# Gated cross-attention and mixture-of-experts block on eight cores: keys projected per head, scores over 64 dimensions with two key chunks on the two halves of TensorE

## Chip, cores and metric

One Trainium2 chip (trn2), eight cores. Each core computes one batch element by itself; no core waits for another. The metric is the device time in microseconds of the slowest core.

## What is computed

For each of 8 batch elements, x is 256 x 128 and the context 1601 x 128 (fp32):

```
h  = layernorm(x)
q  = (h Wq + bq) / 8        k = ctx Wk + bk       v = ctx Wv + bv      16 heads of 64
x1 = x + tanh(g0) * ((concat_h softmax(q_h k_h^T) v_h) Wo + bo)
x2 = x1 + tanh(g1) * (expert_shared(h2) + sum over the best 2 of 7 experts of weight * expert(h2)),  h2 = layernorm(x1)
expert(h) = (silu(h Wg) * (h Wu)) Wd,  128 -> 352 -> 128
```

TensorE's products are made of fp32 numbers split into a high part (fp32r) and the remainder: hi*hi + lo*hi + hi*lo, three matmuls for one product ("split3"). So what comes out of PSUM is mostly evacuated twice: ScalarE copies the high part, VectorE subtracts it from the bank to give the low part, and with that the bank is free.

## The kernel before, in words

**Scores through a product with Wk.** Keys are never made. For a pair of heads `queries_pair` makes q (QO bank, 256 columns), and for each head `queries` multiplies it with Wk transposed, contraction over that head's 64 rows, which gives q Wk^T, 128 x 256. Scores of head n, query tile qt (two tiles of 128) are then that times the transposed context `ctxT`, contraction over all 128 dimensions, in four chunks of keys (512, 290, 512, 288 columns), one bank each of S (`score_chunk`, 3 matmuls a chunk). The term q.bk, the same for all keys of a row, is no part of these scores; it is computed apart (`G`, `q_dot_bk`, `c_sum`) and enters only the exponential's shift (`exp_shift`).

**PSUM.** S: 4 banks (one query tile's scores), T: 2 banks in turn (transposes), PV: 1 (weighted values), QO: 1 (queries, values, projection). `bank_order` lists the users of T and QO in order; `bank_for` and `qo_for` wait until the user two (T) or one (QO) places back has been evacuated.

**A head on each engine.** Every engine runs a sequence written out by hand, in order; semaphores join them.
- TensorE (loop at line 1229): four score chunks of tile 0 with transposes of the preceding head's probabilities between them (`transpose_probs`, groups 0 to 6; four 128 x 128 tiles each, group 6 the ragged last key), values for later heads (`values`, two tickets in most heads), weighted values of head n-1, projection of head n-2; tile 1 in the same way. Chunks 0 and 2 of a tile wait for the exponential that read banks 0 and 1, or 2 and 3, of the tile ahead.
- ScalarE (loop at line 559): exponentials in two parts (802 and 799 elements, each with an accumulator read), high parts of transposed probabilities (`probs_hi`), of queries, copies of values (`copy_v`) and of the attention output (`copy_o`).
- VectorE (loop at line 820): maximum of every chunk (`chunk_maximum`), row maximum, shift, low parts (`probs_lo`, `qA_lo`, `qp_lo`), denominators, `accumulate` of the projection into x1.
- GpSimd (lines 366 to 466): splits Wq, Wv; then the staged values; and the experts' weights (`split_expert`). Expert 0 goes to `w_first`, 1 and 2 to `w_spare`, a tile of their own, and 3 to 7 to `w_over`, which lies over attention tiles. Expert 3 waits for the last query pair and last values, expert 4 for the last query (line 451), expert 5 for the last scores (line 454). For experts 6 and 7 ScalarE makes the high part. Between 6 and 7 GpSimd computes the inverse deviation of the second layernorm (line 457, L358 in the profile).
- SyncE: loads. x, then ctx in four groups with bv, bk and Wv between them; weights; from line 316 the experts, two raw buffers, each load behind the split that frees its buffer.

After the last projection TensorE fills with `keep_warm(24)`, then come layernorm 2 and eight experts in turn.

```
def score_chunk(n, qt, c):        # before, L1136
    if c % 2 == 0 and u:
        pe.wait_ge(exp_done, 2 * (u - 1) + c // 2 + 1)
    split3(S[:, c, 0:w], lambda s: qT[:, n % 2, s, qt*P:(qt+1)*P], lambda m: ctxT[:, m, at:at + w], ...)
```

Of the kernel before, what the change touches and what calls it, by code (L numbers as in the profile page):

```python
# [11 lines left out]
P = 128  # L32
# [7 lines left out]

QT = SQ // P
# [5 lines left out]
HALF = SKE // 2 + SKE // 2 % 2  # L47
CHUNKS = [(0, BANK, BANK), (BANK, HALF - BANK, HALF - BANK),
          (HALF, BANK, BANK), (HALF + BANK, SKE - HALF - BANK, SK - HALF - BANK)]
# [4 lines left out]
WKT_GROUPS = [(0, 1), (1, 3), (4, 4)]  # L54
C_HEADS = [(0, 2), (2, H)]
# [3 lines left out]
SPARE = 2  # L59
OVER = NE - 1 - SPARE  # L60
# [4 lines left out]
LAST_OF = (3, 4, 2, 6)  # L65
DRAIN = {2: 0, 5: 1, 6: 3}
WARM_UP = 12
FILL = (3, 3, 0, 3)
# [14 lines left out]

def bank_order():

    t = [("wkT", 0), "xnT", "bias", ("ctx", 0), ("ctx", 1), ("ctx", 2), ("ctx", 3), ("wkT", 1)]
    qo = [("qp", 0)]
    for n in range(H):
        if n == 2:
            qo.append("c")  # L90
        if n >= 1:
            t += [("P", n - 1, g) for g in (3, 4, 5, 2, 6)]
            qo += [("V", *x) for x in v_tickets(n - 1)[1]]
        t += [("P", n, g) for g in (0, 1)]
        if n == 1:
            t.append(("wkT", 2))
        if n == 0:
            qo.append(("V", 0, 1))
        if n == 1:
            qo += [("V", 0, 5), ("V", 0, 6)]  # L100
        if n >= 2:
            qo.append(("o", n - 2))
        qo += [("V", *x) for x in v_tickets(n)[0]]
        if n + 1 < H:
            qo.append(("qA", n + 1))
        if n % 2 == 0 and n // 2 + 1 < NP:
            qo.append(("qp", n // 2 + 1))
        if n == 3:
            qo.append("crow")
# [29 lines left out]
def build(nc, x, ctx, g_xattn, g_ffn, Wq, bq, Wk, bk, Wv, bv, Wo, bo,  # L139
# [9 lines left out]
    def sem(name):  # L149
# [24 lines left out]
    w_spare = sb("w_spare", [P, SPARE, 2, WCOLS], F32R)  # L174
# [4 lines left out]
    bvw, qbk = wv_raw[:, :].rearrange("p (j d) -> p j d", d=D), wq_raw  # L179
# [17 lines left out]
    cmax = sb("cmax", [P, 2, 4], F32, attn_only)  # L197
    nmax, shift = sb("nmax", [P, 2], F32, attn_only), sb("shift", [P, 2], F32, attn_only)
    den = sb("den", [P, 2, QT, 2], F32, attn_only)
# [3 lines left out]
    sb("over_pad", [P, 6 * H * DH + 2 * SKE + 6 * SQ - OVER * 2 * WCOLS], F32, ffn_late)  # L203
# [16 lines left out]
    bk0_loaded, bk_loaded = sem("bk0_loaded"), sem("bk_loaded")  # L220
# [7 lines left out]
    wq_split, wv_split, wr_split, pool_step = sem("wq_split"), sem("wv_split"), sem("wr_split"), sem("pool_step")  # L228
    g_mult, g_step, c_step = sem("g_mult"), sem("g_step"), sem("c_step")
    qa0_full, qa0_hi, qa0_lo = sem("qa0_full"), sem("qa0_hi"), sem("qa0_lo")  # L230
    c0_full, c0_free = sem("c0_full"), sem("c0_free")
# [4 lines left out]
    scores, chunk_max, neg_max, max_ready, exp_done = (  # L236
        sem(n) for n in ("scores", "chunk_max", "neg_max", "max_ready", "exp_done"))
# [9 lines left out]
    xv = x.rearrange("(t p) d -> p t d", p=P)  # L247
    ov = out.rearrange("(t p) d -> p t d", p=P)
# [3 lines left out]
    bk_rows = bk.rearrange("h f -> (h f)").rearrange("(a n) -> a n", a=1)  # L252
    bk_all = probs[:, 2, 0:H * DH]
    WLOADS = 5 * 16

    def expert(e):
        return w_first if e == 0 else w_spare[:, e - 1] if e <= SPARE else w_over[:, e - 1 - SPARE]

# [19 lines left out]
    def _(sp):  # L278
        def load_ctx(g):
            t0, m = CTX_GROUPS[g]  # L280
            if g < 3:
                sp.dma_start(ctx_raw[:, t0:t0 + m, :], ctx[t0 * P:(t0 + m) * P, :].rearrange("(t p) d -> p t d", p=P)
# [13 lines left out]
        load_ctx(0)  # L296
        for a in range(2):
            sp.dma_start(brow[2 * NP:2 * NP + H, a * DH:(a + 1) * DH], bv).then_inc(bias_loaded, 16)
        sp.dma_start(bk_all[:, PAIR0], bk_rows[:, PAIR0].to_broadcast([P, P])).then_inc(bk0_loaded, 16)
        load_ctx(1)  # L300
        sp.dma_start(wv_raw[:, QUAD0], flat(Wv)[:, QUAD0]).then_inc(wv0_loaded, 16)
        load_ctx(2)
        load_ctx(3)
        sp.dma_start(wq_raw[:, REST], flat(Wq)[:, REST]).then_inc(wq_loaded, 16)
        sp.dma_start(bk_all[:, REST], bk_rows[:, REST].to_broadcast([P, H * DH - P])).then_inc(bk_loaded, 16)
        for i, g in enumerate((g_xattn, g_ffn)):
            sp.dma_start(g_raw[:, i:i + 1], g.rearrange("(a n) -> a n", a=1).to_broadcast([P, 1])).then_inc(g_loaded, 16)
        sp.dma_start(wk_raw[:, REST], flat(Wk)[:, REST]).then_inc(wk_loaded, 16)
        sp.dma_start(wv_raw[:, QUAD_REST], flat(Wv)[:, QUAD_REST]).then_inc(wv_loaded, 16)
# [1090 lines left out]
```

## Time and profile before

| | us |
|---|---|
| median of 3 runs (268.1 to 269.39) | 269.1 |
| the profiled execution: time | 268.7 |
| its span, first to last instruction, slowest core | 266.9 |
| TensorE matmul busy | 254.0 (95%) |
| VectorE busy | 207.6 (78%) |
| ScalarE busy | 175.0 (66%) |
| GpSimd busy | 108.2 (41%) |
| spans of the eight cores | 262.7 to 266.9 |

The profile is of the slowest core. "Idle before" in a row is the time for which that engine had nothing to run ahead of it, followed by what ended the wait. Times of one instruction overlap with those of the next on the same engine by some 0.1 us, so what an operation occupies is read from one start to the next. PE is TensorE, PEld its weight loads, DVE VectorE, ACT ScalarE, POOL GpSimd.

### The profile page before, as it was taken

The numbers are of one execution on the slowest core, as the hardware profiler recorded it, in microseconds if no ns is written. First come the engines' busy times: TensorE is split into PE (matmuls) and PEld (weight loads), VectorE is DVE, ScalarE is ACT, GpSimd is POOL, SyncE is SP. The second block draws the span as 40 slices with busy tenths as digits, with TensorE's granted clock in tenths as the row PEclk, the third lists the DMA queues.
The fourth block names the chain that finished last, engine by engine and source line by source line (L and its number), as shares of the span: only waits on it lengthen the run. The fifth ranks groups of instructions, "written<-read, shape, count | busy, mean of one in ns | idle before, by whom it ended". The sixth has DMA issues, their size and how long they took to land.

```text
span 266.9 us, 5248 instructions; the slowest of 8 cores (262.7 to 266.9 us)
## 1 busy us (share of the span) xinstructions
PE 254.0 (95%) x1835; PEld 233.6 (88%) x1835; DVE 207.6 (78%) x520; ACT 175.0 (66%) x368; POOL 108.2 (41%) x118
## 2 busy tenths in 40 slices
PE   5799999999999999999999999999998999889995
PEld 4588789999999999999999999999986888889994
DVE  2357998878887988787879887878779799539975
ACT  2225776777677667776777777777775767446763
POOL 4179871333333545151518060615194427440000
PEclk9959999999999999999999999999999999999999
DMA  4696000000140020000000200000004020200000
GB/s 92 186 240 100 2 2 4 0 0 2 25 139 0 4 81 0 2 1 2 0 2 0 82 2 0 2 0 4 0 19 145 2 81 2 81 2 0 4 1 20
DMA packets 11657, 8.91 MB, mean 33 GB/s; under 512 B 1566, under 2 KB 11120, under 8 KB 11632
## 3 DMA queue, kind: packets, MB, share of 16 engines
q1 hardware_dynamic: 11312, 8.44, 12.3%
q8 instruction: 15, 0.25, 0.3%
q10 hardware_dynamic: 320, 0.14, 0.2%
q14 instruction: 10, 0.08, 0.1%
HBM read 8.45 MB, written 0.13 MB: 32 GB/s over the span
## 4 chain that ended last, share of the span: by engine, by line
PE 81%; DVE 7%; DMA 4%; ACT 3%; issue 1%; POOL 1%; SPq 1%; DVEq 0%; POOLq 0%
PE S L1039 25%; PE PV L1184 16%; PE T L1161 16%; PE QO L1039 9%; PE S L1320 4%; DMA ctx_raw<-in_ctx 4%; PE QO L1194 2%; DVE cmax L754 2%; PE T L1320 2%; PE PV L1352 2%; ACT probs L538 1%; DVE probsT L750 1%; PE QO L1352 1%; POOL w_over L413 1%; DVE dsum L772 1%
## 5 line engine op out<-in xcount | busy, mean ns | idle before, releaser
L1039 PE MATMUL S<-ctxT,qT 128*128 128x512 f32 (+2 forms) x384 | 90.5, 365 | 0.6 <-ACT probs L538 0.6
L524 ACT ACTIVATE probsT<-T 128x512 fp32r<-128x512 f32 x94 | 56.4, 601 | 44.2 <-PE T L1161 44.1
L754 DVE TENSOR_REDUCE cmax<-S 128x1 f32<-128x512 f32 (+2 forms) x128 | 70.2, 568 | 17.3 <-PE S L1039 15.7
L1039 PEld LDWEIGHTS S<-ctxT,qT 128*128 128x128 f32 x384 | 63.1, 194 | 7.2 <-ACT probs L538 0.8
L1161 PE MATMUL T<-ident,probs 128*128 128x128 f32 (+1 forms) x406 | 63.2, 275 | 2.2 <-DVE probsT L750 1.9
L425 POOL TENSOR_TENSOR vs<-vstage,ones 128x512 fp32r<-128x512 f32 (+1 forms) x24 | 23.2, 968 | 97.0 <-ACT vstage L500 97.0
L750 DVE TENSOR_TENSOR probsT<-T,probsT 128x512 fp32r<-128x512 f32 x94 | 62.3, 679 | 0.0
L538 ACT ACTIVATE probs<-S,shift 128x802 f32<-128x802 f32 x64 | 59.0, 929 | 0.5 <-DVE shift L768 0.2
L1184 PE MATMUL PV<-probsT,vs 128*128 128x256 f32 (+1 forms) x416 | 57.0, 284 | 0.1
L1161 PEld LDWEIGHTS T<-ident,probs 128*128 128x128 f32 (+1 forms) x406 | 48.5, 140 | 9.6 <-DVE probsT L750 2.6
L1184 PEld LDWEIGHTS PV<-probsT,vs 128*128 128x128 f32 (+1 forms) x416 | 51.4, 188 | 0.6 <-issue 0.3
L427 POOL TENSOR_TENSOR vs<-vstage,vs 128x512 fp32r<-128x512 f32 (+1 forms) x24 | 28.6, 1191 | 1.9
L1039 PE MATMUL QO<-wv_s,ctxT 128*128 128x256 f32 (+1 forms) x138 | 22.2, 294 | 0.0
L1039 PEld LDWEIGHTS QO<-wv_s,ctxT 128*128 128x128 f32 (+1 forms) x138 | 17.6, 184 | 0.0
L500 ACT ACTIVATE vstage<-QO 128x512 f32<-128x512 f32 (+1 forms) x24 | 13.5, 563 | 4.0 <-PE QO L1039 2.9
L789 DVE SCALAR_TENSOR_TENSOR x<-QO,rden,x 128x128 f32<-128x128 f32 x32 | 9.7, 345 | 5.5 <-PE QO L1194 5.4
L538 ACT ACTIVATION_READ_ACCUMULATOR probs<-S,shift 128x1 f32 x64 | 13.1, 205 | 0.0
L413 POOL TENSOR_TENSOR w_over<-w_raw,w_over 128x960 fp32r<-128x960 f32 x5 | 11.2, 2245 | 3.5 <-ACT w_over L609 2.5
L1194 PE MATMUL QO<-wo,o_sb 128*128 128x128 f32 x64 | 10.1, 281 | 0.7 <-ACT o_sb L543 0.7
L410 POOL TENSOR_TENSOR w_over<-w_raw,ones 128x960 fp32r<-128x960 f32 x3 | 5.4, 1785 | 12.8 <-PE QO L1039 6.9
L694 DVE SCALAR_TENSOR_TENSOR qp<-QO,bcol,qp 128x256 fp32r<-128x256 f32 x8 | 3.9, 483 | 7.7 <-ACT qp L483 7.7
L1205 PE MATMUL S<-ident 128*128 128x128 f32 x45 | 8.1, 343 | 1.7 <-POOL ident L335 1.7
(182 smaller groups left out, 308.9 us busy)
## 6 DMA issues: line engine op xcount, KB each, us to landing
w_raw<-in_L_ffn_routed_gate SPq DMA_DIRECT2D x7, 176.0 KB, 2.3
w_raw<-in_L_ffn_routed_up SPq DMA_DIRECT2D x7, 176.0 KB, 2.4
wo<-in_L_xattn_Wo SPq DMA_DIRECT2D x2, 512.0 KB, 11.9
w_raw<-in_L_ffn_routed_down SPq DMA_DIRECT2D x14, 64.0 KB, 2.2
ctx_raw<-in_ctx SPq DMA_DIRECT2D x3, 256.0 KB, 8.7
wq_raw<-in_L_xattn_Wq SPq DMA_DIRECT2D x1, 448.0 KB, 10.0
probs<-in_L_xattn_bk SPq DMA_DIRECT2D x1, 448.0 KB, 10.8
wk_raw<-in_L_xattn_Wk SPq DMA_DIRECT2D x1, 448.0 KB, 8.3
```

The source lines that it names most:

```text
L413: pool.tensor_tensor(w[:, 1, full], w_raw[:, k, full], w[:, 0, full].bitcast(F32), ALU.subtract)
L425: pool.tensor_tensor(part(0), raw, ones[0:n, 0:1].unsqueeze(2).to_broadcast([n, m * QH, DH]), ALU.mult).then_inc(v_step, 1)
L427: pool.tensor_tensor(part(1), raw, part(0).bitcast(F32), ALU.subtract).then_inc(v_split, 1)
L524: act.activation(probsT[:, n % 2, 0, kt:kt + 4, qt * P:(qt + 1) * P], bank.rearrange("p (m q) -> p m q", m=4), ACT.Copy).then_inc(signal, 1)
L538: act.activation(probs[:, u % 3, at:at + w], S[:, 2 * part:2 * part + 2, :].rearrange("p c n -> p (c n)")[:, 0:w], ACT.Exp, bias=shift[:, ...
L750: dve.tensor_tensor(part(1), bank.rearrange("p (m q) -> p m q", m=4), part(0).bitcast(F32), ALU.subtract).then_inc(signal, 1)
L754: dve.tensor_reduce(cmax[:, qt, c:c + 1], S[:, c, 0:CHUNKS[c][2]], AX.X, ALU.max).then_inc(chunk_max, 1)
L1039: last = pe.matmul(o, stationary(s), moving(m), start=start and i == 0, stop=stop and i == 2)
L1161: last = pe.transpose(bank[0:w, i * P:(i + 1) * P], probs[:, (2 * n + qt) % 3, kt * P:kt * P + w], ident[:, :])
L1184: last = pe.matmul(PV[:, 0:SQ], vs[0:w, q % 2, kt, a, :, :].rearrange("p s f -> p (s f)"), probsT[0:w, n % 2, s, kt, :], start=(kt == 0 an ...
L1194: last = pe.matmul(QO[:, t * D:(t + 1) * D], o_sb[:, n % 2, t * P:(t + 1) * P], wo2[:, n, :], start=True, stop=True)
L1320: last = pe.matmul(o[0:n, :], expert(e)[:, s, part * HID + at:part * HID + at + n], xnT[:, m, :], start=(i == 0), stop=(i == 2))
```

## The change

- Keys are made: `keys` projects a block of keys, one chunk (now 402, 402, 400, 398 columns) for a window of two adjacent heads, 128 columns of Wk, and adds bk at the evacuation (`key_hi`, `key_lo`). Two blocks a head (three matmuls of 402 columns each), five slots `kk`. Even chunks have windows of heads (2i, 2i+1), odd chunks of (2i-1, 2i), so the two chunks of a pair have the current head in different halves of the partitions.
- `score` contracts 64 rows. For each of three passes it issues the chunk of the one half and then that of the other, into two banks: twelve matmuls for a query tile, in one block. It waits for all exponentials of the tile ahead, and at tile 0 for the latest key block.
- Wk transposed, q Wk^T, q.bk and its parts are gone, and with them the shift. Queries are made once a head for a window of two heads.
- The exponential has three parts (804, 400, 397), the maxima three instructions (804 in one, 400, 397).
- Scores are no longer between other work; the sequences of TensorE, ScalarE and VectorE are rewritten.
- `w_spare` is gone (`kk`, `wk_s` take space); experts 1 to 7 go to `w_over`, experts 1 to 4 wait for the last query and the last key block.
- x, ctx and the output are laid out with adjacent rows in one partition (the order of keys doesn't matter to the result); bk isn't broadcast any more; the biases come as rows into the probabilities' tile, cleared by GpSimd first, and go through one transpose into `S`.

```diff
 V_GROUPS = ...
-SPARE = 2
-OVER = NE - 1 - SPARE
+OVER = NE - 1
-LAST_OF = (3, 4, 2, 6)
-DRAIN = {2: 0, 5: 1, 6: 3}
+LAST_OF = (3, 4, 5, 6)
+DRAIN = {5: 0, 6: 1}
+CHUNKS = [(0, 402, 402), (402, 402, 402), (804, 400, 400), (1204, SKE - 1204, SK - 1204)]
+PARTS = [(0, 804), (804, 400), (1204, SK - 1204)]
+def key_blocks(n):
+    return [(0, 0), (1, -1), (2, 0), (3, -1)] if n < 0 else [(1, n + 1), (3, n + 1)] if n % 2 == 0 else [(0, n + 1), (2, n + 1)]
+def keys_ready(n):
+    made = [(m, i) for m in range(-1, H - 1) for i, (c, j) in enumerate(key_blocks(m)) if j == key_window(n, c)]
+    return 1 + max(T_AT[("K", m, i)] for m, i in made)
...
 SyncE
-        load_ctx(0)
+        for g in range(4):
+            load_ctx(g)
+        sp.dma_start(wv_raw[:, QUAD0], ...)
+        sp.wait_ge(bias_room, 1)
         for a in range(2):
             sp.dma_start(brow[...bv...]).then_inc(bias_loaded, 16)
...
 GpSimd
-            if q == 2:
-                split_expert(1)
-        split_expert(2)
-        pool.wait_ge(qo_full, max(QO_AT[("V", H // QH - 1, len(V_GROUPS) - 1)], QO_AT[("qp", NP - 1)]) + 1)
-        split_expert(3)
-        pool.wait_ge(qo_full, QO_AT[("qA", H - 1)] + 1)
-        split_expert(4)
+        pool.wait_ge(qo_full, QO_AT[("q", H - 1)] + 1)
+        pool.wait_ge(t_full, T_AT[("K", H - 2, 1)] + 1)
+        for e in range(1, 5):
+            split_expert(e)
         pool.wait_ge(scores, 8 * H)
         split_expert(5)
...
 TensorE
+        def keys(n, i):
+            c, j = key_blocks(n)[i]
+            split3(bank[:, 0:w], lambda s: window(wk_s, s, j), lambda m: ctxT[:, m, at:at + w]).then_inc(t_full, 1)
+        def score(n, qt):
+            if qt == 0:
+                pe.wait_ge(qo_free, freed(("q", n)))
+                pe.wait_ge(t_free, keys_ready(n))
+            if u:
+                pe.wait_ge(exp_done, 3 * u)
+            for pair in ((0, 1), (2, 3)):
+                for i, (s, m) in enumerate(SCORE_PASSES):
+                    for c in pair:
+                        w, half = CHUNKS[c][1], (c + n) % 2
+                        rows = slice(half * DH, (half + 1) * DH)
+                        last = pe.matmul(S[:, c, 0:w], qT[rows, (n + 1 - half) % 3, s, qt * P:(qt + 1) * P],
+                                         kk[rows, SLOT_OF[(c, key_window(n, c))], m, 0:w], start=(i == 0), stop=(i == 2))
```

The new sequences of a head (n >= 2; hi and lo are the copies of ScalarE and the residuals of VectorE, P(n,g) a group of transposed probabilities):

```
TensorE: score(n,0), P(n-1,3), P(n-1,4), weighted values(n-2; 2, 3), P(n-1,5), values, weighted values(n-1,0), P(n-1,6), keys(n,0),
         score(n,1), P(n,0), P(n,1), queries(n+1), weighted values(n-1,1), P(n,2), project(n-2), keys(n,1), values
ScalarE: hi P(n-1,3), P(n-1,4); exp(n,0) part 0; copy_o(n-2); hi P(n-1,5); exp(n,0) parts 1, 2; copy_v; hi P(n-1,6); key_hi(n,0);
         hi P(n,0), P(n,1); q_hi(n+1); exp(n,1) parts 0, 1, 2; hi P(n,2); key_hi(n,1); copy_v
VectorE: maximum(n,0); lo P(n-1,3); den_sum; lo P(n-1,4); reciprocal; lo P(n-1,5); gate; lo P(n-1,6); key_lo(n,0);
         maximum(n,1); lo P(n,0), P(n,1); q_lo(n+1); accumulate(n-2); lo P(n,2); key_lo(n,1)
```

## Rows read from the trace of the kernel before

**Rows 1.** Chain that ended last, in order of time: start us, us, what.
```profile
44.24 0.71 PE S L1039 x3
...
212.98 0.70 PE S L1039 x3
```

**Rows 2.** Busy time by stretch: PE, PEld, DVE, ACT, POOL (instructions), PEclk, DMA, GB/s.
```profile
44.24:212.98 168.74, 167.41 (x1225) 154.34 (x1225) 137.99 (x336) 119.71 (x248) 68.26 (x64) 1.00 0.07 21
```

**Rows 3.** Timeline of TensorE in head 7 (start us, us, engine, line, operation).
```profile
109.96 0.86 PE L1039 MATMUL S<-ctxT,qT 128*128 128x512 f32 x3
110.67 0.60 PE L1161 MATMUL T<-ident,probs 128*128 128x128 f32 x4
111.02 1.36 PE L1039 MATMUL S<-ctxT,qT 128*128 128x290 f32 x6
112.22 0.60 PE L1161 MATMUL T<-ident,probs 128*128 128x128 f32 x4
...
113.41 0.95 PE L1039 MATMUL QO<-wv_s,ctxT 128*128 128x256 f32 x6
114.20 1.10 PE L1184 MATMUL PV<-probsT,vs 128*128 128x256 f32 x8
115.14 0.65 PE L1194 MATMUL QO<-wo,o_sb 128*128 128x128 f32 x4
...
119.74 0.61 PE L1039 MATMUL QO<-qp,wkT 64*128 64x256 f32 x3
120.29 0.66 PE L1161 MATMUL T<-ident,probs 128*128 128x128 f32 x4
```

**Rows 4.** Timeline of ScalarE in head 7.
```profile
112.85 0.60 ACT L524 ACTIVATE probsT<-T 128x512 fp32r<-128x512 f32 x1 [0.95 <-PE T L1161]
113.34 0.38 ACT L543 ACTIVATE o_sb<-PV 128x256 f32<-128x256 f32 x1
...
114.89 0.93 ACT L538 ACTIVATE probs<-S,shift 128x802 f32<-128x802 f32 x1
...
115.80 0.93 ACT L538 ACTIVATE probs<-S,shift 128x799 f32<-128x799 f32 x1
```

**Rows 5.** Timeline of VectorE in heads 7 and 8.
```profile
113.77 0.16 DVE L758 TENSOR_REDUCE nmax<-cmax 128x1 f32<-128x4 f32 x1
...
115.82 0.61 DVE L789 SCALAR_TENSOR_TENSOR x<-QO,rden,x 128x128 f32<-128x128 f32 x2 [0.33 <-PE QO L1194]
...
121.15 1.28 DVE L750 TENSOR_TENSOR probsT<-T,probsT 128x512 fp32r<-128x512 f32 x2
```

**Rows 6.** Groups by shape, whole span (xcount, busy us, mean ns, idle before).
```profile
L754 DVE TENSOR_REDUCE cmax<-S 128x1 f32<-128x512 f32 x64 | 43.9, 687 | 16.2 <-PE S L1039 15.6
L754 DVE TENSOR_REDUCE cmax<-S 128x1 f32<-128x290 f32 x32 | 14.5, 453 | 1.0
L694 DVE SCALAR_TENSOR_TENSOR qp<-QO,bcol,qp 128x256 fp32r<-128x256 f32 x8 | 3.9, 483 | 7.7 <-ACT qp L483 7.7
L483 ACT ACTIVATE qp<-QO,bcol 128x256 fp32r<-128x256 f32 x8 | 3.8, 479 | 5.1 <-PE QO L1039 5.1
```

**Rows 7.** Timeline of GpSimd from 221 us on.
```profile
221.28 1.79 POOL L410 TENSOR_TENSOR w_over<-w_raw,ones 128x960 fp32r<-128x960 f32 x1 [5.96 <-PE S L1039]
...
225.76 0.47 POOL L414 TENSOR_TENSOR w_over<-w_raw,w_over 96x128 fp32r<-96x128 f32 x1
228.74 2.24 POOL L413 TENSOR_TENSOR w_over<-w_raw,w_over 128x960 fp32r<-128x960 f32 x1 [2.52 <-ACT w_over L609]
...
233.18 0.70 POOL L358 TENSOR_TENSOR rstd<-var_eps,power 128x2 f32<-128x2 f32 x1 [1.78 <-DVE var_eps L668]
```

**Rows 8.** Waits, whole span: engine, tile, releaser, us in total, times, longest.
```profile
PEld QO L1039 <- issue: 2.5, 15, 0.2
```

**Rows 9.** Busy time by stretch, columns as in rows 2.
```profile
13.00:17.00 4.00, 3.53 (x16) 2.94 (x15) 2.47 (x5) 1.58 (x3) 2.29 (x5) 0.63 0.94 295
```

More of the change, by code:

```diff
@@ L330, in _ @@
     def _(pool):
+        pool.memset(brow, 0.0).then_inc(bias_room, 1)
         pool.memset(ident[:, :], 0.0).then_inc(consts, 1)
@@ L351, in two_parts, with split_weight @@
             pool.tensor_tensor(lo, raw, hi.bitcast(F32), ALU.subtract).then_inc(done, 1)
[L353 to L354 removed]
+        def split_weight(parts, raw, cols, done, pad=0):
+            to = slice(pad + cols.start, pad + cols.stop)
+            two_parts(parts[:, 0, to], parts[:, 1, to], raw[:, cols], ones[:, 0:1].to_broadcast([P, cols.stop - cols.start]), done)
         def inverse_deviation(n):
@@ L387, in _ @@
             rows, heads = slice(a * DH, (a + 1) * DH), slice(a * H // 2, (a + 1) * H // 2)
-            cols = slice(2 * NP + heads.start, 2 * NP + heads.stop)
+            cols = slice(BV + heads.start, BV + heads.stop)
             steps[0] += 1
@@ L1054, in qo_for @@
                 pe.wait_ge(v_staged, staged)
-        def transpose_wk(i):
-            bank = bank_for(("wkT", i))
-            pe.wait_ge(wk_loaded if i else wk0_loaded, 16)
-            j0, m = WKT_GROUPS[i]
-            for j in range(m):
-                last = pe.transpose(bank[:, j * P:(j + 1) * P], wk_raw[:, (j0 + j) * P:(j0 + j + 1) * P], ident[:, :])
-            last.then_inc(t_full, 1)
         def transpose_ctx(g):
@@ L1090, in q_dot_bk, with queries @@
-        def q_dot_bk(i):
-            if i:
-                qo_for("c")
-            bank = QO if i else PV
-            if i == 0:
-                pe.wait_ge(qa0_lo, 1)
-            h0, h1 = C_HEADS[i]
-            w = h1 - h0
-            pe.wait_ge(g_step, 3 * i + 3)
-            pe.wait_ge(t_free, T_AT["bias"] + 1)
-            for t in range(QT):
-                at = 2 * w * t
-                pe.matmul(bank[:, at:at + 2 * w], xnT[:, 0, t * P:(t + 1) * P], G_s[:, :, h0:h1], start=True, stop=False)
-                pe.matmul(bank[:, at:at + w], xnT[:, 1, t * P:(t + 1) * P], G_s[:, 0, h0:h1], start=False, stop=False)
-                last = pe.matmul(bank[:, at:at + w], ones[:, :], cprod[:, h0:h1], start=False, stop=True)
-            last.then_inc(qo_full if i else c0_full, 1)
+        def queries(j):
+            qo_for(("q", j))
+            pe.wait_ge(wq_split, 1 if j <= 0 else 2 if j <= 2 else 3)
+            ready = {0: (t_hi, T_AT["xnT"] + 1), 2: (t_free, T_AT["xnT"] + 1)} if j < 0 else {}
+            split3(QO[:, 0:SQ], lambda s: window(wq_s, s, j), lambda m: xnT[:, m, :], ready=ready).then_inc(qo_full, 1)
@@ L1155, in transpose_probs @@
             tiles = key_tiles(g)
-            part = 0 if g in (0, 3) else 1
-            u = 2 * n + tiles[-1][0]
-            pe.wait_ge(exp_done, 2 * u + part + 1)
+            qt, kt = tiles[-1]
+            keys_in = min((kt + 1) * P, SK)
+            pe.wait_ge(exp_done, 3 * (2 * n + qt) + 1 + next(i for i, (at, w) in enumerate(PARTS) if keys_in <= at + w))
             for i, (qt, kt) in enumerate(tiles):
@@ L1167, in weighted_values @@
             t0, m = CTX_GROUPS[g]
-            last = 5 if n == H - 1 and g == 2 else LAST_OF[g]
+            last = LAST_OF[g]
             if drains(n, last):
```

570 lines of the change are left out of this document (242 added, 328 removed).

## Prediction, written before the changed kernel was run

> **What bounds the kernel now.** I read the chain that ended last and found it almost all TensorE, then took two of its pieces as milestones: the first score matmuls of head 2 and of head 15 [rows 1]. Between them lie thirteen heads in 168.7 us, 12.98 us a head. The busy times of that stretch [rows 2] say which engine sets this pace: TensorE is busy for 167.4 of 168.7 us, VectorE for 138.0, ScalarE for 119.7. So TensorE's stream bounds the heads, VectorE has 2.4 us of room in each head and ScalarE 3.8 us. The timeline of TensorE gives the pieces of a head [rows 3]; the timelines of ScalarE and VectorE and the groups by shape give what an operation occupies there [rows 4 to 6]. Last, GpSimd's timeline from 221 us on [rows 7] shows how the attention hands over to the feed-forward part.
>
> **What TensorE gains.** All costs are start to next start. Today nine score matmuls with 3,942 columns take 0.71 + 1.20 = 1.91 us [rows 3], so the 4,806 columns of one query tile take 2.33 us, a head 4.66. Afterwards a query tile is six pairs of 402 columns with 64 rows each. Both of a pair have different rows and different banks, and I take it that they run side by side. A slot then costs about 0.20 us (0.71 / 3 for 512 columns, scaled, with its fixed part); bounds are 0.20 (fully side by side) and 0.40 (one after the other). The trace has 64-row matmuls only singly: the three query matmuls take 0.55 us where three full ones take 0.39 (six in 0.79), and TensorE's weight load sat idle 15 times, 0.17 us each, ahead of them for nothing that the profile shows [rows 3, 8]. I read this as the cost of entering the 64-row form and charge 0.2 us at either end of each score block. A head then costs: scores 2 x (1.2 + 0.4) = 3.2 instead of 4.66; queries 0.39 instead of 0.55 + 0.17 + half of 0.39 = 0.9; new key blocks, six full matmuls of 402 columns, 1.2. TensorE's work falls by 0.8 us a head, from 12.98 to about 12.2. The Trainium skill (TensorE: Matmul & The Clock Gate, Part 3, Measured speedup) has four row tiles at 3.07 times, not 4; an estimate from it for two tiles is 1.53 times, a slot of 0.26. By that the forecast would be some 5 us later; the sum does not use it.
>
> **What the others are given.** ScalarE: the exponential is cut in three parts instead of two. One part of 802 elements occupies 0.91 us with its accumulator read [rows 4]; 400 elements cost, by the slope of about 0.83 ns an element (0.60 and 0.38 us for 512 and 256) [rows 4], 0.58. So 2.07 us a query tile instead of 1.82. Two key copies a head are new: 0.48 us for 256 elements with a bias [rows 6], so 0.60 for 402 (0.50 occupied). ScalarE gains 1.3 us a head, well inside its room. VectorE: the maximum of 512 elements takes 0.687 us, of 290 0.453 [rows 6], 1.05 ns an element; 804 in one instruction 0.99 (0.91 occupied), 400 0.57 (0.49). Three replace four, and the shift is gone: 0.3 us less a tile. Two key residuals of 0.64 us come. Net 0.5 us a head. By load alone nobody exceeds TensorE's 12.2.
>
> **But order, not load.** Engines work in order, so I walk one head, 0 being the start of its first score block. The first pair of chunks is visible at 0.70. VectorE: maxima to 1.61, 2.10, 2.67, row maximum to 2.87 (0.16 with 0.04 before it) [rows 5]. ScalarE: first exponential 2.90 to 3.81, copy of o to 4.15, a copy of transposed probabilities (0.49 [rows 4]) to 4.64, parts two and three to 5.79. TensorE needs 6.6 to reach the second score block (transposes 0.35 a group, values 0.79, weighted values 0.94 per eight matmuls [rows 3], keys 0.6). It waits for little. Next, ScalarE has V's copy 0.49, the ragged transpose 0.28 and the first key copy 0.60: 7.16. VectorE's key residual stands **ahead of the second tile's maxima**: 7.75. From there maxima, row maximum and exponentials again, 4.3 us: 12.05. Now the tail: projection waits for the query residual, which stands behind two probability residuals (0.60 to 0.64 each [rows 5]): 11.65, visible 12.3; accumulate 0.53 (two at 0.61 less the overlap [rows 5]), then a residual 0.60, then the **second key residual** 0.64: 14.1. ScalarE's own path (exponentials 12.05, copy 0.49, key copy 0.60, residual 0.64) gives 13.8. The next score block waits for that residual at its very start, both pairs, though the first needs only older keys. So a head takes **14.1 us**, and TensorE idles nearly 2 of them. Where no V copy falls into the middle (head 14), 13.65.
>
> **Sum.** Start: eight weight transposes, a 512 KB broadcast of bk and the q.bk columns go; ctx comes in one run per partition and first in SP's queue; GpSimd's and ScalarE's queues get a wait for a cleared brow, and SP's: behind that last one stand the bv loads and all late weights. Eight key tickets share T's two banks, TensorE's bias transpose needs six loads now. I see gains and losses of 1 to 3 us each, nothing decisive, and put head 2 at 44.8 (44.24 now); bounds 42 and 48. Head 15 starts at 44.8 + 12 x 14.1 + 13.65 = 227.7 instead of 212.98: **+14.7**.
> Handover: GpSimd occupies 4.95 us for one expert (221.28 to 226.23) and 2.7 for one whose high part ScalarE makes [rows 7]. Today GpSimd splits experts 1 to 3 in idle time ahead of head 15, and still waits 5.96 us for the last scores [rows 7]. Now w_spare is gone and experts 1 to 4 wait until the last query and key block have been made, 1.5 us ahead of head 15. Then 5 x 4.95 + 2.7 = 27.4 us pass before the inverse deviation, 25.9 us into head 15, instead of 233.18 - 212.98 = 20.2 [rows 1, 7]: **+5.7**. The attention itself would be ready at about 19. TensorE idles for some 5 us ahead of it. After a lull the trace shows a granted clock of 0.63 over 4 us at the start [rows 9], a mixture of 2.4 and 1.2 GHz; forty feed-forward matmuls of 256 columns at the lower level, 0.107 us more each, would cost 4 us, none of them nothing; I take **+1.5**.
> Sum 21.9 us. The profiled execution took 268.7 us around its span of 266.9, the median is 269.1, 0.4 more: 269.1 + 21.9 = **291 us**.
>
> **Rivals.** (a) Load decides, not order: the loop closes in TensorE's 12.2 us because hand-overs that I put in line overlap. For it: every engine's load fits into 12.2. Against: the two waits named are in the code, and the key copy cannot start before ScalarE's exponentials end. Head 15 would start at 203.4, 9.6 earlier than now; with 5.7 + 1.5 behind: 267. It decides below 12.4 us a head. Chance 0.17: 0.13 faster, 0.04 same.
> (b) The halves don't run side by side. Slot 0.40: first pair visible at 1.3, second at 2.5, which moves the first maxima by 0.9 and the second block by as much as 0.5 more. About 15.5 a head: 309 us. For it: the three single 64-row matmuls are no faster than full ones. Against: no shared rows or banks. 0.11.
> (c) The handover is not GpSimd's: splits or loads go faster than in line, and attention's end decides: 284 us. 0.10.
> Forecast: 0.62, own range 284 to 299 (0.3 us a head either way makes 4, the start 3, the clock 1.5).
>
> **Numbers.** Faster by over 0.5% 0.13, within 0.5% 0.04, slower 0.83; half a per cent is about what a measurement of this kernel can tell from no change. The range leaves out most of (a), 0.14, and half of (b), 0.06: 268 to 307.
>
> **What would show it.** Step one: a query tile's twelve score matmuls in 1.2 to 1.6 us and pairs that start together; at 2.4 rival (b) holds. Step two: TensorE idle by 1.5 to 2 us a head, in front of each head's first score block, released by VectorE's key residual kk; the second tile's maxima start right behind a kk residual. Step three: head to head 13.8 to 14.4. Step four: GpSimd without a pause from just before head 15 to the inverse deviation, some 27 us, and TensorE idle there. If TensorE is over 97% busy between heads, the walk is wrong and (a) right; if the step from head to head is right and the total isn't, it is start or handover.

## The result, and the profile after

The changed kernel takes **306.5 us** (median of 4 runs, 306.17 to 307.07) where the kernel before takes 269.1: a ratio of 1.140, 95% interval 1.136 to 1.144. The forecast was 291 us with a range of its own of 284 to 299, and an outer range of 268 to 307 that also took in a part of rivals (a) and (b). The measured time lies outside the first and half a microsecond inside the second. Some executions, three of the five of e7 among them, have the cores of a die at a lower granted clock and take some per cent longer; times and ratios in this text are those of the others. The profiled execution has a span of 304.4 us on its slowest core, 37.5 more than before; the forecast had 21.9. The first rows are the profile's summary of the changed kernel, as in the table of before: busy time and share, then the granted clock in 40 slices, then the chain that ended last, by engine.

```profile
PE 257.5 (85%) x1889; PEld 222.7 (73%) x1889; DVE 208.8 (69%) x468; ACT 194.7 (64%) x457; POOL 111.0 (36%) x126
...
PEclk9967979999999999999999999999988999879999
...
PE 34%; ACT 24%; DVE 22%; issue 9%; POOL 5%; DMA 3%; SPq 2%; DVEq 0%; ACTq 0%
```

TensorE's busy time went up by 3.5 us only, VectorE's by 1.2. ScalarE's went up by 20, and is still at 64%. What is new is the chain: it runs through three engines in turn where it had been TensorE's alone. Stretches of the same core, columns as in rows 2: heads 1 to 13, head 14, from the last exponential to the inverse deviation, and the rest.

```profile
38.04:226.37 188.33, 167.79 (x1277) 142.52 (x1278) 140.53 (x300) 136.24 (x322) 57.20 (x55) 0.99 0.04 10
226.37:241.86 15.49, 13.03 (x90) 11.10 (x90) 10.91 (x23) 9.55 (x23) 1.26 (x1) 0.89 0.00 1
253.20:269.23 16.03, 8.98 (x64) 8.57 (x64) 6.43 (x18) 4.34 (x10) 14.87 (x12) 0.84 0.38 107
269.23:304.40 35.17, 31.48 (x257) 30.71 (x255) 24.40 (x74) 20.25 (x46) 3.33 (x3) 0.98 0.02 6
```

Where before had 167.4 busy us in 168.7 [rows 2], no engine is full now: TensorE 89%, VectorE 75%, ScalarE 72%. This is a loop bound by its order. One head of TensorE's timeline shows the places where it stops (to be held against rows 3; counted from one second tile, at 118.29, to the next, at 132.67):

```profile
118.29 1.37 PE L1068 MATMUL S<-kk,qT 64*128 64x402 f32 x12
119.59 1.09 PE L1081 MATMUL T<-ident,probs 128*128 128x128 f32 x8
120.44 0.60 PE L986 MATMUL QO<-xnT,wq_s 128*128 128x256 f32 x3
120.88 1.10 PE L1104 MATMUL PV<-probsT,vs 128*128 128x256 f32 x8
122.37 0.66 PE L1081 MATMUL T<-ident,probs 128*128 128x128 f32 x4 [0.39 <-DVE probsT L730]
123.36 0.71 PE L1114 MATMUL QO<-wo,o_sb 128*128 128x128 f32 x4 [0.33 <-DVE qT L697]
123.83 0.80 PE L986 MATMUL T<-ctxT,wk_s 128*128 128x398 f32 x3
124.78 0.98 PE L986 MATMUL QO<-wv_s,ctxT 128*128 128x256 f32 x6
126.03 1.37 PE L1068 MATMUL S<-kk,qT 64*128 64x402 f32 x12 [0.27 <-issue]
127.32 1.09 PE L1081 MATMUL T<-ident,probs 128*128 128x128 f32 x8
```

Start to next start, a tile's twelve score matmuls take 1.30 us (118.29 to 119.59). Before, nine took 1.91 us for 3,942 columns, which makes 2.33 for the 4,806 of now. What ends TensorE's stops is in most cases a residual of VectorE. Over the thirteen heads from 53.17 to 241.86 (us in total, times, longest):

```profile
PE S L1068 <- issue: 7.7, 12, 1.4
PE T L1081 <- DVE probsT L730: 5.4, 14, 0.4
PE QO L1114 <- DVE qT L697: 4.3, 13, 0.3
```

VectorE's timeline in the same head:

```profile
124.11 0.61 DVE L763 SCALAR_TENSOR_TENSOR x<-QO,rden,x 128x128 f32<-128x128 f32 x2 [0.80 <-PE QO L1114]
124.64 0.68 DVE L730 TENSOR_TENSOR probsT<-T,probsT 128x512 fp32r<-128x512 f32 x1
125.29 0.63 DVE L705 SCALAR_TENSOR_TENSOR kk<-T,bcol,kk 128x398 fp32r<-128x398 f32 x1
126.89 0.99 DVE L735 TENSOR_REDUCE cmax<-S 128x1 f32<-128x804 f32 x1 [0.97 <-PE S L1068]
...
133.41 0.64 DVE L705 SCALAR_TENSOR_TENSOR kk<-T,bcol,kk 128x402 fp32r<-128x402 f32 x1
...
133.97 0.98 DVE L735 TENSOR_REDUCE cmax<-S 128x1 f32<-128x804 f32 x1
```

The second key residual ends at 125.92 and the next head's scores start at 126.03 (TensorE's row names "issue" there, since the wait was put down to no record; the times tell who it was). The first key residual ends at 134.05, and the second tile's maximum starts as it ends, though scores were issued at 132.67. From head to head that makes 14.2 to 14.4 us in most heads. Heads are counted from 0 throughout.

**Sum of the 37.5 us.** Heads 2 and 15 start at 53.17 and 241.86 instead of 44.24 and 212.98 [rows 1]. So 8.9 us are from the start, 20.0 from thirteen heads, 7.2 from head 15 to the inverse deviation (27.37 for 20.20 us [rows 1, 7]) and 1.4 from what follows (35.17 for 33.7). The slowest core is not the same one in the two profiles; the averages over the eight cores are 8.3 us from the start, 20.1 from the thirteen heads and 8.5 from the rest.

### The profile page after: what moved, and what is told of

It is laid out like the page before. It is cut to its first block, busy times and chain, and to the rows that moved or that the text cites. A ratio compares the mean times of both kernels' runs of the same rounds, so it can differ in the third digit from the quotient of the medians.

```text
span 304.4 us, 5402 instructions; the slowest of 8 cores (299.0 to 304.4 us)
## 1 busy us (share of the span) xinstructions
PE 257.5 (85%) x1889; PEld 222.7 (73%) x1889; DVE 208.8 (69%) x468; ACT 194.7 (64%) x457; POOL 111.0 (36%) x126
## 4 chain that ended last, share of the span: by engine, by line
PE 34%; ACT 24%; DVE 22%; issue 9%; POOL 5%; DMA 3%; SPq 2%; DVEq 0%; ACTq 0%
ACT probs L541 11%; PE S L1068 8%; DVE cmax L738 5%; ACT probsT L524 5%; DVE cmax L735 4%; PE T L1081 4%; PE QO L986 4%; PE S L1229 4%; DVE probsT L730 4%; PE QO L1114 3%; DVE kk L705 3%; ACT kk L491 3%; DVE x L763 2%; POOL w_over L422 2%; ACT vstage L500 2%
## 5 line engine op out<-in xcount | busy, mean ns | idle before, releaser
L541 ACT ACTIVATE probs<-S,nmax 128x804 f32<-128x804 f32 (+2 forms) x96 | 66.9, 706 | 0.5
L1068 PE MATMUL S<-kk,qT 64*128 64x402 f32 (+2 forms) x384 | 47.2, 380 | 13.3 <-issue 9.1
L1068 PEld LDWEIGHTS S<-kk,qT 64*128 64x128 f32 x384 | 36.2, 199 | 21.1 <-issue 18.2
L735 DVE TENSOR_REDUCE cmax<-S 128x1 f32<-128x804 f32 x32 | 31.7, 991 | 15.7 <-PE S L1068 15.6
L738 DVE TENSOR_REDUCE cmax<-S 128x1 f32<-128x400 f32 x64 | 33.3, 562 | 0.0
L986 PE MATMUL T<-ctxT,wk_s 128*128 128x402 f32 (+2 forms) x102 | 28.0, 387 | 1.8 <-DVE ctxT L692 1.1
L436 POOL TENSOR_TENSOR vs<-vstage,vs 128x512 fp32r<-128x512 f32 (+1 forms) x24 | 28.6, 1192 | 1.9
L705 DVE SCALAR_TENSOR_TENSOR kk<-T,bcol,kk 128x402 fp32r<-128x402 f32 (+2 forms) x34 | 21.5, 633 | 5.9 <-ACT kk L491 4.5
L491 ACT ACTIVATE kk<-T,bcol 128x402 fp32r<-128x402 f32 (+2 forms) x34 | 20.4, 599 | 6.3 <-PE T L986 6.3
L986 PEld LDWEIGHTS T<-ctxT,wk_s 128*128 128x128 f32 x102 | 17.5, 199 | 3.1 <-DVE ctxT L692 1.7
L541 ACT ACTIVATION_READ_ACCUMULATOR probs<-S,nmax 128x1 f32 x96 | 19.5, 203 | 0.0
```

Source lines behind the costliest of these rows:

```text
L436: pool.tensor_tensor(part(1), raw, part(0).bitcast(F32), ALU.subtract).then_inc(v_split, 1)
L491: act.activation(kk[:, SLOT_OF[(c, j)], 0, 0:w], bank[:, 0:w], ACT.Identity, bias=bcol[:, BK + j + 1:BK + j + 2]).then_inc(t_hi, 1)
L541: act.activation(to, of, ACT.Exp, bias=nmax[:, qt:qt + 1], accum_out=den[:, n % 2, qt, part:part + 1]).then_inc(exp_done, 1)
L705: dve.scalar_tensor_tensor(part(1), bank[:, 0:w], bcol[:, BK + j + 1:BK + j + 2], part(0).bitcast(F32), ALU.add, ALU.subtract).then_inc(t_ ...
L735: dve.tensor_reduce(cmax[:, qt, 0:1], S[:, 0:2, 0:KW], AX.XY, ALU.max).then_inc(chunk_max, 1)
L738: dve.tensor_reduce(cmax[:, qt, c - 1:c], S[:, c, 0:CHUNKS[c][2]], AX.X, ALU.max).then_inc(chunk_max, 1)
```

## Experiments

Twelve kernels, each compared with the kernel before on the same chip; e1 and so on are their numbers. One per cent of ratio is 2.7 us; the changed kernel stands at 1.140.

**e1: do the pairs matter?** The chunk loop goes outside, so that each half gets its three matmuls in a row.

```
-                for i, (s, m) in enumerate(SCORE_PASSES):
-                    for c in pair:
+                for c in pair:
+                    for i, (s, m) in enumerate(SCORE_PASSES):
```

> The changed kernel with its twelve score matmuls of a query tile issued chunk by chunk, so that neighbours in the stream mostly lie on the same half. If the halves do run side by side (twelve matmuls in 1.30 us now) and the loop through VectorE and ScalarE sets the pace: a tile takes 2.0 to 2.4 us, the first two chunks are visible 0.45 us later in each of the two tiles, 0.9 us a head, about 319 us. If the order of issue is no matter, or TensorE's short time has another reason: 306.5 us and 1.3 us a tile as before. If TensorE's load set the pace: 2 us a head more, 335 us.

Measured: 307.7 us, ratio 1.140 [1.136, 1.144]; a tile takes 1.30 us as before the edit. The expectation missed: the halves overlap just as well when three matmuls for one stand in the queue ahead of three for the other. The trace tells more, since the last two chunks of a tile differ in width: three matmuls of 400 columns are issued and then three of 398, but they start in turn, 400, 398, 400, 398, at 125.78, 125.83, 125.96, 126.01, 126.15 and 126.20 (core 6), and so in 237 of the 256 score blocks of the eight cores. TensorE began work for the other half ahead of matmuls that stood before it. The order of issue buys nothing here, and this run cannot say whether the halves run side by side; e7 can.

**e7: both chunks on the same half.** Rows 0 to 63 for all score matmuls (the scores are those of another head's keys and queries, so the output is another one; number and shape of the matmuls are the same).

```
-                        rows = slice(half * DH, (half + 1) * DH)
+                        rows = slice(0, DH)
```

> The changed kernel with all score matmuls on rows 0 to 63 (in half of the chunks these are the scores of a neighbouring head, so the output is another one). The run in order of chunks kept 1.30 us a tile, so either the halves overlap even three matmuls apart, or a 64-row matmul is by itself as short as 0.108 us. Halves side by side: a tile takes 2.2 to 2.6 us, and VectorE sees the first pair 0.5 to 0.6 us and the second 1.1 us later; about 0.5 to 0.9 us for each of two tiles a head, 317 to 330 us. Short by itself: 1.30 us a tile and 306.5 us.

Measured: 347.2 us, ratio 1.292 [1.288, 1.296], some 41 us more than the changed kernel; 317 to 330 us were expected. TensorE's timeline (two tiles, what follows each, and the next head's start), then busy time and granted clock (0.93) of 60 to 240 us:

```profile
147.17 2.44 PE L1068 MATMUL S<-kk,qT 64*128 64x402 f32 x12 [0.60 <-issue]
149.55 1.09 PE L1081 MATMUL T<-ident,probs 128*128 128x128 f32 x8
...
163.06 2.43 PE L1068 MATMUL S<-kk,qT 64*128 64x402 f32 x12 [0.60 <-issue]
...
196.25 4.34 PE L1068 MATMUL S<-kk,qT 64*128 64x402 f32 x12 [1.73 <-DVE kk L705]
```

```profile
60.00:240.00 180.00, 166.40 (x1056) 149.28 (x1054) 118.80 (x244) 109.09 (x268) 48.94 (x47) 0.93 0.04 10
```

A tile takes 2.38 us instead of 1.30, and a head 15.89 (147.17 to 163.06). So in the changed kernel the halves do run side by side, 1.83 times as fast as on one. Sixteen heads of 1.5 us explain 24 of the 41 us. The rest is what I had not expected: behind waits of up to 1.73 us the granted clock falls, a tile then takes up to 4.34 us and a head 17.4 to 19.0.

**e2: waits by pair.** The first pair waits only for its own key block and its own exponential.

```
             for pair in ((0, 1), (2, 3)):
+                if qt == 0:
+                    pe.wait_ge(t_free, keys_ready(n, pair))
+                if u:
+                    pe.wait_ge(exp_done, 3 * u - (2 if pair[0] == 0 else 0))
```

> The changed kernel, but a tile's first pair of chunks waits only for the key block and the exponential part that it needs, the second pair for the rest. Order theory (the second key residual gates each head): a gain of some 0.25 us in the heads where a value ticket and its wait for the projection's accumulation stand in front anyway, up to 0.85 us in the four heads where none does: 6 us in all, 300 us. Load theory: nothing, 306.5 us.

Measured: 296.5 us, ratio 1.101 [1.095, 1.107], 10.5 us less, where 6 were expected. TensorE's timeline, head 14 and 15:

```profile
216.15 0.81 PE L1069 MATMUL S<-kk,qT 64*128 64x402 f32 x6
217.57 0.82 PE L1069 MATMUL S<-kk,qT 64*128 64x400 f32 x6 [0.61 <-DVE kk L705]
...
229.56 0.81 PE L1069 MATMUL S<-kk,qT 64*128 64x402 f32 x6
```

The wait of 1.40 us ahead of twelve matmuls has become 0.61 between six and six, and now names VectorE's kk. Head 14 takes 13.41 us instead of 15.49, many of the others 14.07. On a core whose clock never fell in these heads (core 5), the thirteen heads take 187.4 us in the changed kernel and 180.8 in e2: 6.6 us, near the forecast of the order theory. The gain beyond it has two sources that I had not counted: the spells of the lower clock, 1.3 us each, are gone on all cores, and head 0 takes 12.9 us where it took 15.0 to 16.7. Head 15 starts 12.3 us earlier (229.56), but the inverse deviation only 10.3 (258.94): GpSimd's line takes 29 us here too, from 229.76 on.

**e8: the residual itself.** From head 4 on, VectorE's key residual covers two columns (the rest of the low parts is what a former block left there).

```
+            w = w if n < 4 else 2
             part = lambda m: kk[:, SLOT_OF[(c, j)], m, 0:w]
```

> The changed kernel with VectorE's residual of a key block cut from about 402 columns to 2 from the fifth head's blocks on (the low part of most keys is then stale), 0.5 us less in each of two places a head. Order theory: the first stands ahead of the second tile's maxima, which could start 0.44 us earlier (then the scores themselves bind), the second gates the next head, where TensorE would be ready 0.27 us earlier, more in four heads: 0.7 us in each of 11 heads, 8 us, 298 us. Load theory, or residuals off the loop: 306.5 us.

Measured: 297.0 us, ratio 1.107 [1.103, 1.110], 9 us less. Heads of 13.67 us (124.00 to 137.68), 0.7 less, for 2 x 0.6 us taken from VectorE; TensorE is 94.5% busy (75.60 of 80 us) and VectorE only 72%. This edit takes work away as well as moving what stands behind it, so it can't tell the residual's place in the line from VectorE's load. e2 can: it takes no work from anybody.

**e3 and e4: does TensorE's load decide?** Both leave out the low parts of the probabilities in the weighted values, thirteen matmuls a head of 0.94 / 8 us each [rows 3], 1.5 us: e3 in the changed kernel, e4 in the kernel before.

```
-                for s in range(2):
-                    last = pe.matmul(PV..., probsT[0:w, n % 2, s, kt, :], ...)
+                last = pe.matmul(PV..., probsT[0:w, n % 2, 0, kt, :], ...)
```

> The changed kernel with the low parts of the probabilities left out of the weighted values: 13 matmuls of 256 columns a head fewer, 1.5 us of TensorE's time a head. Evacuations and their order stay. Order theory: TensorE's time isn't on the loop, 0 to 3 us gained, 304 to 306.5 us. Load theory: 13 to 15 heads times 1.5 us, about 285 us.

> The kernel before with the same leaving out of the low parts in the weighted values. Both theories say that TensorE sets the pace there: 1.5 us a head less, until VectorE's 10.5 us and its waits bind: 249 to 255 us. If it gains as little as its counterpart of the changed kernel, the reading of the kernel before was wrong: 265 us or more.

Measured: e3 306.9 us, ratio 1.137 [1.133, 1.140]; e4 261.3 us, ratio 0.969 [0.965, 0.972]. Twenty-four microseconds of TensorE's work are worth nothing in the changed kernel, so rival (a) is out. In the kernel before they are worth 8.5 us, where 14 to 20 were expected:

```profile
107.10 0.93 PE L1039 MATMUL S<-ctxT,qT 128*128 128x512 f32 x3 [0.28 <-ACT probs L538]
...
119.88 0.93 PE L1039 MATMUL S<-ctxT,qT 128*128 128x512 f32 x3 [0.64 <-ACT probs L538]
```

On that core head 2 starts at 43.68 and head 15 at 205.68, 12.46 us a head instead of 12.98, though 1.5 us of work left each; ahead of a head TensorE now waits for the exponential (the head shown takes 12.78). So the kernel before stood only half a microsecond a head above its own loop over ScalarE and VectorE, and TensorE's stream set its pace, as the prediction says, but by that half microsecond only. A lighter TensorE alone had little more to give.

**e5 and e6: ScalarE in the handover.** In the changed kernel's profile the handover has a second path. ScalarE's timeline, then TensorE's:

```profile
264.78 1.00 ACT L617 ACTIVATE w_over<-w_raw 128x960 fp32r<-128x960 f32 x1 [7.09 <-DMA w_raw<-in_L_ffn_routed_down]
265.69 0.29 ACT L618 ACTIVATE w_over<-w_raw 96x128 fp32r<-96x128 f32 x1
265.89 0.36 ACT L545 ACTIVATE o_sb<-PV 128x256 f32<-128x256 f32 x1
```

```profile
266.50 1.19 PE L1114 MATMUL QO<-wo,o_sb 128*128 128x128 f32 x4 [5.75 <-ACT o_sb L545]
267.49 4.39 PE L1125 MATMUL S<-ident 128*128 128x128 f32 x24
271.72 0.38 PE L1208 MATMUL T<-ident,xn 128*128 128x128 f32 x2
...
273.56 2.15 PE L1229 MATMUL S<-xnT,w_first 128*128 128x256 f32 x16
```

The copy of the last attention output, ready to go at 260.75, stands behind the high part of expert 6, whose weights land 7 us late because GpSimd frees the raw buffer late. e5 puts the copy first; e6 does so too, moves both high parts behind experts 0 and 2 of the feed-forward part, and lets GpSimd compute the inverse deviation ahead of experts 5 and 6.

```
e5:  act.wait_ge(scores, 8 * H)
-    expert_hi(ACT_SPLITS[0])
     copy_o(H - 1)
+    expert_hi(ACT_SPLITS[0])
e6, GpSimd:
+    inverse_deviation(2 * (QT * 2 + 1))
     split_expert(5)
     split_expert(6)
-    inverse_deviation(2 * (QT * 2 + 1))
```

> The changed kernel, ScalarE's copy of the last head's output moved ahead of its high part of expert 6, which waits for a raw buffer that GpSimd frees late (copy at 265.9 us, although the weighted values end at 260.8). Theory two covers: the copy and the projection come 5 us earlier, but GpSimd's queue (splits 1 to 6 ahead of the inverse deviation, end 268.8) is as late: 0.4 us gained, 306 us. If ScalarE's queue alone sets the handover: 5 to 6 us gained, 301 us.

> The changed kernel with both queues cleared: ScalarE's high parts of experts 6 and 7 move behind the silu of experts 0 and 2, and GpSimd takes the inverse deviation ahead of the splits of experts 5 and 6. Theory two covers: the deviation starts as soon as the attention is ready and split 4 is done, 263.4 instead of 269.2 us; with less idling of TensorE ahead of the feed-forward part 0 to 1.5 us more: 299 to 301 us. If the handover weren't the splits: 306.5 us. If the experts' splits come too late for the feed-forward part: 306 us or more, with TensorE waiting inside it.

Measured: e5 308.2 us, ratio 1.147 [1.145, 1.149], slower than the changed kernel by 0.6%; e6 305.2, ratio 1.136 [1.134, 1.138], whose interval overlaps that of the changed kernel, so that no gain is shown. TensorE in e5:

```profile
261.87 2.78 PE L1125 MATMUL S<-ident 128*128 128x128 f32 x24
270.65 0.66 PE L1208 MATMUL T<-ident,xn 128*128 128x128 f32 x2 [6.00 <-DVE xn L682]
...
274.15 3.75 PE L1229 MATMUL S<-xnT,w_first 128*128 128x256 f32 x16
```

The projection came 5 us earlier and nothing else did: GpSimd's inverse deviation stayed at 269.42. So the two paths covered each other: in the changed kernel GpSimd was through with expert 6 at 268.8 and VectorE, behind ScalarE's copy and the projection, had the variance at 269.15. In both kernels TensorE idles for some 6 us here, and what stands behind the idling runs at the lower clock. In the changed kernel that is the 24 filling transposes, 4.39 us, and expert 0's sixteen matmuls behind them take 2.15. In e5 the transposes ran ahead of the gap, in 2.78 us, and the sixteen matmuls behind it took 3.75.

In e6 the inverse deviation does come 5.3 us earlier (263.93), but four of the five are given back: from the first expert matmul to the end it takes 35.8 us instead of 31.7. The two stretches, e6 and then the changed kernel, columns as in rows 2:

```profile
267.82:303.60 35.78, 31.79 (x238) 31.08 (x238) 25.63 (x72) 21.02 (x47) 7.04 (x6) 0.91 0.07 20
272.66:304.40 31.74, 28.61 (x238) 28.05 (x238) 23.69 (x72) 18.66 (x43) 1.50 (x2) 1.00 0.02 5
```

The same 238 matmuls keep TensorE busy for 3.2 us more, at a granted clock of 0.91 instead of 1.00; expert 0's sixteen take 3.76 us behind a gap of 1.67. Of waits inside the feed-forward part, which I had named as the danger, there is one new one, 0.86 us for ScalarE's yT. So 299 to 301 us was wrong mostly because of the clock and not because of the splits that were moved back.

**e9: take GpSimd's line out.** GpSimd's splits of experts 1 to 4 touch two columns; TensorE reads expert 0's weights in their place.

```
+            if 1 <= e <= 4:
+                full = slice(0, 2)
```

> GpSimd's splits of experts 1 to 4 touch two columns instead of 960, and TensorE reads expert 0's weights in their place (the output is another one; TensorE's work is the same). It takes some 16 us of GpSimd's work out of the handover and nothing else. Theory of the handover (GpSimd sets its end): the last weighted values (260.75 in the changed kernel's profile) decide instead, the inverse deviation comes at 263.5 instead of 269.2, the kernel takes 299 to 303 us (303 if TensorE starts the experts at the lower clock, 1.9 us more). Rival (c), the handover is not GpSimd's: 306.5 as before.

Measured: 300.9 us, ratio 1.119 [1.115, 1.123], 5.6 us less. GpSimd and TensorE:

```profile
265.10 0.71 POOL L372 TENSOR_TENSOR rstd<-var_eps,power 128x2 f32<-128x2 f32 x1 [2.13 <-DVE var_eps L679]
```

```profile
262.87 0.68 PE L1116 MATMUL QO<-wo,o_sb 128*128 128x128 f32 x4 [0.67 <-ACT o_sb L547]
```

The inverse deviation stands 21.8 us into head 15 (243.30 on this core) instead of 27.4, and now GpSimd waits for VectorE. GpSimd's line does set the end of the handover in the changed kernel, and rival (c) is out.

**e11: the same term, with the result kept.** Expert 1 is split as soon as the last values are made; its place lies over Wv and the first key columns only.

```
+        pool.wait_ge(qo_full, 1 + max(QO_AT[("V", H // QH - 1, g)] for g in range(len(V_GROUPS))))
+        pool.wait_ge(t_full, T_AT[("K", 2, 1)] + 1)
+        split_expert(1)
         pool.wait_ge(qo_full, QO_AT[("q", H - 1)] + 1)
```

> GpSimd splits expert 1 right after the last values, several us ahead of the last query, instead of behind it (its place overlaps only Wv and the first key columns). The same numbers come out. Theory: GpSimd's line is 4.9 us shorter, the raw buffers turn over earlier, inverse deviation at 264 instead of 269.2; 301 to 303.5 us. Rival (c): 306.5. If what follows on the experts' splits takes it back, as in the run that only moved the deviation forward: 305.

Measured: 302.1 us, ratio 1.124 [1.119, 1.129], 4.2 us less. Head 15 starts at 241.57, the inverse deviation at 265.06: 23.5 us.

**e10: the start.** The loads of bv go ahead of ctx, and 26 idle transposes stand in TensorE's gaps up to the first scores.

```
+        keep_warm(4)
         keys(-1, 1)
         transpose_ctx(2)
+        keep_warm(5)
         transpose_ctx(3)
+        keep_warm(5)
         keys(-1, 2)
         keys(-1, 3)
+        keep_warm(12)
```

> Start alone: the two loads of bv go ahead of ctx in SyncE's queue, and 26 idle transposes fill TensorE's gaps between the first key blocks. If the late bias (2.03 us of waiting) and the lower clock (12 score matmuls in 2.37 instead of 1.30 us, three times) are what makes the start long: 302.5 to 304.5 us. If the chain of evacuations of the first key blocks through two banks is: 305.5 to 306.5, and over 307 if the fills stand in the way.

Measured: 304.1 us, ratio 1.131 [1.127, 1.135], 2.4 us less. TensorE's first scores in e10, and then in the changed kernel:

```profile
20.20 1.35 PE L1068 MATMUL S<-kk,qT 64*128 64x402 f32 x12
```

```profile
17.02 0.28 PE L1009 MATMUL T<-ident,ctx_raw 65*128 65x65 f32 x1 [0.63 <-DVE kk L705]
17.90 2.08 PE L986 MATMUL T<-ctxT,wk_s 128*128 128x400 f32 x6 [0.60 <-DVE ctxT L692]
21.38 2.37 PE L1068 MATMUL S<-kk,qT 64*128 64x402 f32 x12 [1.40 <-issue]
```

The tile takes 1.35 us instead of 2.37, but still begins at 20: the evacuations between the tickets remain. So the low clock is the smaller part of the start. What a late bias costs this run doesn't tell: with bv out of the way TensorE waits 1.20 us for bk instead, and the transpose of the biases starts at 8.80 instead of 8.99.

**e12: e2, e10 and e11 together**, all with the result kept.

> Three edits that keep the result, together: waits by pair (10.0 us less alone), the start, expert 1 early. If they are different terms of one sum: 289 us (306.5 - 10 - 3 - 4.5). If they share a path: 292 to 296. No theory has it below the kernel before.

Measured: 289.6 us, ratio 1.078 [1.074, 1.082]: 16.7 us less than the changed kernel, where the parts alone make 10.5 + 2.4 + 4.2 = 17.1. Within the intervals, about 1 us each, they are separate terms of one sum. It is the best version found, and still 7.8% behind the kernel before.

## Why the prediction was right, and which terms were off

The total was 15.6 us short (288.8 us of span forecast, 304.4 measured). The direction was right, and so were two of the three mechanisms, the loop bound by order and GpSimd's line in the handover; the start was not worked out. The shortfall is 8.4 us of start, 4.0 of heads 2 to 13, 1.8 of head 14 and 1.5 of handover, all of one sign. That 306.5 us still lies in the outer range is luck: its upper end stood at 307 for the sake of rival (b), which did not happen, and the range of the forecast itself ended at 299.

**What TensorE gains: held.** 1.30 us a tile, where 1.6 were forecast: 1.2 for the matmuls and 0.4 for entering and leaving the 64-row form. The two matmuls of a pair start within 0.02 us of each other, the second pair 0.29 us behind the first and each later one 0.18 behind the last, so the form costs some 0.1 us once and not 0.4. That is 0.6 us a head less than forecast for the scores, and yet the head as a whole came out as forecast, so other pieces were put too low by as much. The busy time of 118.29 to 132.67 is 13.15 us, but it counts a modelled end past each of the five places where the stream stops (1.10 against 0.94 for eight weighted values, 0.66 against 0.41 for four transposes, 0.98 against 0.78 for values, and so on, 0.9 in all); start to next start it is some 12.2. The Trainium skill (TensorE: Matmul & The Clock Gate, Part 3, Measured speedup vs the span model) has 3.07 times for four row tiles, from which the prediction estimates 1.53 for two. e7 against the changed kernel shows 1.83 for a tile, so the measurement decides.

**Order, not load: held.** e3 (nothing for 24 us less work of TensorE), e2 (10.5 us for a wait) and e8 (9 us for a residual) say the same. The second sign, TensorE idle by 1.5 to 2 us in front of each head's first score block, came out only in part. The idle time is 1.6 us a head (20.9 us in the thirteen from 53.17 to 241.86), but only 0.6 of it stands there, 1.40 in four heads and 0.27 in most; the rest stands in the second half of the head, ahead of transposes (up to 0.4) and of the projection (up to 0.3). The walk names the residual behind the projection and not the one behind the transposes. Mis-sized: 14.1 us a head were 14.43 on average from head 2 to head 14 (head 3, with the constant row's matmul, 15.27), 4.0 us in twelve heads, where the forecast's own margin was 0.3 a head.

**Head 14: 13.65 forecast, 15.49 measured**, 1.8 us. Head 14's scores came at the lower clock behind a wait of 1.40 us:

```profile
226.37 2.37 PE L1068 MATMUL S<-kk,qT 64*128 64x402 f32 x12 [1.40 <-issue]
234.14 1.38 PE L1068 MATMUL S<-kk,qT 64*128 64x402 f32 x12
241.86 1.36 PE L1068 MATMUL S<-kk,qT 64*128 64x402 f32 x12 [1.40 <-issue]
```

Where the clock held, the same head took 14.2 (223.53 to 237.75 on core 4), so 0.55 is the walk's error and 1.3 the clock.

**The start: the term that failed.** "I see gains and losses of 1 to 3 us each, nothing decisive": head 2 was put at 44.8 with bounds of 42 and 48, and started at 53.17. It was not walked. Before, TensorE transposed three ctx groups ahead of the first scores and made no keys (14.96). Now it transposes all four and makes four key blocks, eight tickets through T's two banks (the prediction calls all eight key tickets), each with a copy and a residual in line, and the scores begin at 21.38. That is 6.4 us. Heads 0 and 1 take 16.66 and 15.13 instead of 14.84 and 14.44, the other 2.5.

This division is the profiled cores' own. The core with the longest span is 3 us later at head 2 than its seven neighbours (49.1 to 50.4), which get the full clock back a tile earlier, and the slowest core before was 2.5 us behind its own. Averaged over eight cores the first scores come at 20.5 instead of 13.0 and head 2 at 50.2 instead of 41.9: 7.5 of 8.3 us are lost ahead of the first score matmul. e10 took 2.4 us off the time, but it brings head 2 forward by only half a microsecond on average (49.7). That the rest is the chain of evacuations rests on the waits shown at e10, for kk and for ctxT; no run takes the chain out.

**The handover: held, 1.5 short.** GpSimd's line took 28.6 us from its start (240.60) to the inverse deviation, 27.4 forecast, with two waits for loads of 0.57 and 0.50. I had not seen that the late raw buffer also holds up ScalarE's copy. It cost nothing by itself (e5). **The clock after the lull:** +1.5 forecast, +1.4 measured from the inverse deviation to the end, but not by cold expert matmuls: the 24 filling transposes did (4.39 us for 2.78), and held up the feed-forward's first transposes: the first expert matmul starts 3.43 us behind the inverse deviation (272.66), 2.3 before the change.

The rivals: (a) falls with e3, (b) with e7, which at 15.89 us a head shows the 15.5 that it would have been, (c) with e9 and e11. By their own times (a) would have given 267 us, (b) 309 and (c) 284. (b)'s time is the nearest to what was measured, and e7 shows that it is so for another reason.

## What to carry to other kernels

A kernel whose bounding engine is at 99% is bounded by that engine only as long as the loop over the others closes faster (e4: half a microsecond a head): walk the loop before trading its work for evacuations on other engines, and walk the start too, since what now has to be made before the first use is paid once and overlaps with little. A wait for several products should stand at the first use of each (e2), and a residual that nobody needs yet should not stand ahead of one that gates the loop. Where one transfer's buffer is freed by an engine that is late, look at everything queued behind its landing, and expect a second path of the same length: removing one of two gains nothing.

## What was unexpected of the hardware

- Two groups of three 64-row matmuls overlap on the two halves even when one group is issued wholly ahead of the other (e1, 1.30 us for twelve, against 2.38 on one half in e7). In e1 matmuls for the two halves start in turn, 0.05 us apart, though each half's three are issued together: the order in which they start is not the order of the program.
- TensorE's granted clock fell in gaps much shorter than that of the start, and not in each: behind waits of 1.40 us at 226.37 it fell on five cores and not on three, at 111.64 on the slowest core it did not. In part because of this the cores' spans spread over 299.0 to 304.4 us with clocks of 0.983 to 0.961. The three cores without a spell behind head 2 have the shortest spans (299.0 to 300.1), and the slowest core, which is the metric, has a spell and the latest start. e7, with TensorE 92% busy between 60 and 240 us, had a clock of 0.93 there, and the changed kernel with 89% had 0.99.
- Idle transposes did not keep the clock when they stood ahead of a gap (e5: 2.78 us, then 6.00 us idle, then sixteen matmuls in 3.75). Behind a gap of 5.75 us, in the changed kernel, they took the slow stretch on themselves: 4.39 us, and the sixteen matmuls in 2.15.
